# Moving the input-term products to VectorE and reordering the block stage of a graph-and-Mamba kernel on 8 cores

### Which function is being tuned?

```python
x = x + gnn(layernorm(x), adj)        # x: (2048, 256), adj: (2048, 2048)
x = x + ffn(layernorm(x))

def gnn(x, adj):
    a = adj + eye
    d = a.sum(1) ** -0.5
    return relu((d[:, None] * a * d[None, :]) @ x @ W.T + b)

def ffn(inputs):                      # D_MODEL 256, D_IN 512, N 16, DT_RANK 32, K 4, E 8
    x1 = mamba(rmsnorm(inputs)) + inputs
    return moe(rmsnorm(x1)) + x1      # softmax gate over 8 dense experts with SiLU

def mamba(x):
    xs, res = split(x @ W_in)
    u = silu(causal_conv4(xs) + conv_b)
    dt, B, C = split(u @ W_x)         # 32, 16, 16 columns
    delta = softplus(dt @ W_dt + b_dt)
    h = scan(h * exp(delta * A) + delta * u * B)
    y = (h * C).sum(-1) + u * Dp
    return (y * silu(res)) @ W_out
```

### Which lines change?

Four parts. (1) du and bu0 of every block are made by VectorE instead of GpSimd, and b0 alternates between two rows of SBUF. (2) The orders within a stage are new: on VectorE delta stands between graph rows and norms, then du, bu0 and the scan; on ScalarE softplus, the copy of b0 and the decay of block b-2 stand ahead of SiLU; on TensorE the transpose of unit b+2 stands ahead of the x projection, and the graph products are dealt out otherwise. (3) Newton's step of VectorE takes three instructions instead of four. (4) The three halo columns of the convolution are moved by GpSimd instead of VectorE.

```diff
--- before.py
+++ after.py
@@ -175,7 +175,7 @@
         wdt_high = shared_parts[:, 1536:1536 + DI]
         b2_sb = view(7184, D)[0:NE]
         preT = view(7184, CD, BL)
-        b0 = view(7696, BL)
+        b0_rows = (view(7696, BL), view(3600, BL))
         pre = view(8208, TB, D)
         xdbl = view(8720, BL)
 
@@ -525,33 +525,23 @@
                 pool.wait_ge(var_made, k + 1)
                 pool.tensor_tensor(qr[:, 0:n], q[:, 0:n], mhalf[:, 0:n], ALU.pow).then_inc(rooted, 1)
 
-            def make_du(b):
-                pool.wait_ge(delta_made, CI * (b + 1))
-                pool.wait_ge(u_made, CI * (b + 1))
-                pool.tensor_tensor(du(b), delta(b), u_buf[:, b % 2], ALU.mult).then_inc(du_made, 1)
-
-            def make_bu0(b):
-
-                pool.wait_ge(b0_kept, b + 1)
-                pool.wait_ge(du_made, b + 1)
-                if b:
-                    pool.wait_ge(scanned0, b)
-                pool.tensor_tensor(bu0, du(b), b0.unsqueeze(1).broadcast_to([P, CI, BL]), ALU.mult)\
-                    .then_inc(bu0_made, 1)
+            def move_halo(b):
+                pool.wait_ge(conv_done, CI * (b + 1))
+                pool.tensor_scalar(stage[:, :, 0:HALO], stage[:, :, BL:BL + HALO], vcol(V_HALO + b + 1),
+                                   None, ALU.mult).then_inc(halo_moved, 1)
 
             root_of_unit(0)
             root_of_unit(1)
             for b in range(NB):
-                if b >= 2:
-                    make_du(b - 2)
-                    make_bu0(b - 2)
-                if b + 2 < len(UNITS):
+                if b == OWN - 1:
                     root_of_unit(b + 2)
-            make_du(OWN - 1)
-            make_bu0(OWN - 1)
-            make_du(OWN)
+                if b < OWN:
+                    move_halo(b)
+                if b < OWN - 1:
+                    root_of_unit(b + 2)
 
             pool.wait_ge(gnn_done, NT)
+            pool.wait_ge(delta_made, CI * NB)
             pool.tensor_tensor(al1, a_late1, late1(delta(OWN)), ALU.mult).then_inc(al_made, 1)
             pool.tensor_tensor(al, a_late, late(delta(OWN)), ALU.mult).then_inc(al_made, 1)
             pool.wait_ge(r_made, 1)
@@ -808,7 +798,7 @@
 
 
                 due = min(NT * TB * b, len(later))
-                cuts = [at + 4, max(at + 13, due), max(at + 19, due), max(at + 24, due)]
+                cuts = [at + 3, max(at + 17, due), max(at + 19, due), max(at + 22, due)]
                 if b == OWN - 2:
 
                     cuts[3] = len(later)
@@ -819,15 +809,13 @@
                     dt_proj(b - 1)
                     first_b(b - 1)
                 gnn(cuts[0], cuts[1])
-                if b == OWN - 1:
+                if b < OWN:
                     turn(b + 2)
+                gnn(cuts[1], cuts[2])
                 x_proj(b)
                 if b == OWN - 1:
                     in_proj(OWN)
                     gate_proj()
-                gnn(cuts[1], cuts[2])
-                if b < OWN - 1:
-                    turn(b + 2)
                 gnn(cuts[2], cuts[3])
                 at = cuts[3]
             dt_proj(OWN)
@@ -1042,9 +1030,9 @@
 
             def keep_b0(b):
                 act.wait_ge(b0_done, b + 1)
-                if b:
-                    act.wait_ge(bu0_made, b)
-                act.activation(b0, ps[:, T_, 0:BL], ACT.Copy).then_inc(b0_kept, 1)
+                if b >= 2:
+                    act.wait_ge(bu0_made, b - 1)
+                act.activation(b0_rows[b % 2], ps[:, T_, 0:BL], ACT.Copy).then_inc(b0_kept, 1)
 
             keep_preT(0)
             act.wait_ge(halo_done, 1)
@@ -1072,12 +1060,18 @@
                 if b == OWN - 1:
                     keep_b0(b - 1)
                     keep_preT(b + 2)
+                if b:
+                    softplus(b - 1)
+                    if b != OWN - 1:
+                        keep_b0(b - 1)
+                if b >= 2:
+                    first_decay(b - 2)
                 for m in range(CI):
                     act.wait_ge(conv_done, CI * b + m + 1)
                     u = u_buf[:, b % 2, m, :]
                     act.activation(u, u, ACT.Silu, bias=vcol(V_CB + m)).then_inc(u_made, 1)
-                if b:
-                    softplus(b - 1)
+                if b < OWN - 1:
+                    keep_preT(b + 2)
                 act.wait_ge(xdbl_done, b + 1)
                 if b:
                     act.wait_ge(bc_saved, 16 * b)
@@ -1088,13 +1082,6 @@
                 act.activation(xdbl[0:XD, :], ps[0:XD, X_, 0:BL], ACT.Copy,
                                scale=vcol(V_XSCALE + b)[0:XD]).then_inc(xdbl_kept, 1)
                 act.activation(dt_parts[XD:P, :], ps[XD:P, X_, 0:BL], ACT.Copy).then_inc(dt_high, 1)
-                if b and b != OWN - 1:
-                    keep_b0(b - 1)
-                if b < OWN - 1:
-                    keep_preT(b + 2)
-                if b and b < OWN:
-                    first_decay(b - 1)
-
             act.wait_ge(pre_made, NT)
             for m in range(0, CI, 2):
                 act.wait_ge(z_done, m + 2)
@@ -1202,11 +1189,9 @@
 
                 me.did(dve.tensor_tensor(t, yv, yv, ALU.mult))
                 me.wait()
-                me.did(dve.tensor_tensor(t, t, v, ALU.mult))
-                me.wait()
-                me.did(dve.tensor_scalar(t, t, -0.5, 1.5, ALU.mult, ALU.add))
-                me.wait()
-                me.did(dve.tensor_tensor(yv, yv, t, ALU.mult))
+                me.did(dve.scalar_tensor_tensor(t, t, -0.5, v, ALU.mult, ALU.mult))
+                me.wait()
+                me.did(dve.scalar_tensor_tensor(yv, t, 1.5, yv, ALU.add, ALU.mult))
                 me.wait()
 
 
@@ -1287,6 +1272,18 @@
                     dve.scalar_tensor_tensor(delta(b)[:, m, :], bank4(DT_)[:, m, :], 0.0, sp[:, m, :],
                                              ALU.max, ALU.add, accum_out=tot[:, m, b:b + 1])\
                         .then_inc(delta_made, 1)
+
+            def make_du(b):
+
+                dve.wait_ge(delta_made, CI * (b + 1))
+                dve.tensor_tensor(du(b), delta(b), u_buf[:, b % 2], ALU.mult).then_inc(du_made, 1)
+
+            def make_bu0(b):
+
+                dve.wait_ge(b0_kept, b + 1)
+                dve.wait_ge(du_made, b + 1)
+                dve.tensor_tensor(bu0, du(b), b0_rows[b % 2].unsqueeze(1).broadcast_to([P, CI, BL]), ALU.mult)\
+                    .then_inc(bu0_made, 1)
 
             def conv(b):
                 at = [0] * CI
@@ -1305,10 +1302,6 @@
                                 at[i] = me.did(ins)
                             else:
                                 ins.then_inc(conv_done, 1)
-                if b < OWN:
-                    dve.wait_ge(conv_done, CI * (b + 1))
-                    dve.tensor_scalar(stage[:, :, 0:HALO], stage[:, :, BL:BL + HALO], vcol(V_HALO + b + 1),
-                                      None, ALU.mult).then_inc(halo_moved, 1)
 
             def first_state(b):
 
@@ -1351,12 +1344,14 @@
                 conv(b)
                 if b < OWN - 1:
                     graph_rows(b + 2)
-                    norms(b + 2)
-                if b == OWN:
-                    first_state(b - 2)
                 if b:
                     make_delta(b - 1)
-                if b >= 2 and b < OWN:
+                if b < OWN - 1:
+                    norms(b + 2)
+                if b:
+                    make_du(b - 1)
+                if b >= 2:
+                    make_bu0(b - 2)
                     first_state(b - 2)
                 split_dt(b)
 
@@ -1384,6 +1379,7 @@
             me.wait()
             me.did(dve.tensor_reduce(after[:, :], tot_after, AX, ALU.add))
             make_delta(OWN)
+            make_du(OWN)
             dve.wait_ge(delta_made, CI * NB)
 
             me.wait()
@@ -1405,6 +1401,7 @@
                                      AX, ALU.max))
             me.wait()
             dve.tensor_scalar(worst[:, :], worst[:, :], -1e30, None, ALU.max).then_inc(worst_made, 1)
+            make_bu0(OWN - 1)
             first_state(OWN - 1)
             dve.wait_ge(worst_turned, 1)
             me.did(dve.tensor_reduce(worst1[:, :], ps[0:1, 1, 0:P], AX, ALU.max))
@@ -1413,7 +1410,7 @@
             dve.tensor_scalar(flag[:, :], worst1[:, :], limit, None, ALU.is_gt).then_inc(flag_made, 1)
             dve.wait_ge(du_made, NB)
             dve.wait_ge(b0_kept, NB)
-            dve.tensor_tensor(bu0, du(OWN), b0.unsqueeze(1).broadcast_to([P, CI, BL]), ALU.mult)\
+            dve.tensor_tensor(bu0, du(OWN), b0_rows[OWN % 2].unsqueeze(1).broadcast_to([P, CI, BL]), ALU.mult)\
                 .then_inc(bu0_made, 1)
             dve.wait_ge(flag_made, 1)
             any_left = dve.value_load(flag[0:1, 0:1])
```

### What does the profiler show before the change?

The page is one execution under the profiler, slowest core; times in us unless marked ns, Lnnn a source line. Parts: engine busy times, 40 slices in busy tenths (PEclk is TensorE's granted clock), DMA queues, the critical chain, the costliest instruction groups (busy, mean ns, idle before and its releaser), DMA issues.

```text
span 362.6 us, 5415 instructions; the slowest of 8 cores (359.6 to 362.6 us)
## 1 busy us (share of the span) xinstructions
PE 293.5 (81%) x1504; PEld 252.8 (70%) x1504; DVE 247.5 (68%) x500; ACT 187.0 (52%) x345; POOL 128.1 (35%) x159
## 2 busy tenths in 40 slices
PE   0198996889998999989887979393525998899995
PEld 0187885668987888877776767272303887899995
DVE  1678899603437374797998978769499874287563
ACT  0476321111044477848385774547986181687450
POOL 1656677660101015151403224022258502955000
PEclk9999999999999999999999998696555999899999
DMA  7999999702001103020303021030000000000001
GB/s 175 208 348 350 334 347 336 278 0 94 24 2 50 71 5 118 18 104 0 120 1 121 0 82 40 0 119 2 5 0 2 1 1 0 2 3 0 2 3 33
DMA packets 6914, 30.78 MB, mean 85 GB/s; under 512 B 856, under 2 KB 1632, under 8 KB 4704
## 3 DMA queue, kind: packets, MB, share of 16 engines
q1 hardware_dynamic: 6448, 29.90, 24.5%
q10 hardware_dynamic: 432, 0.49, 1.0%
HBM read 29.86 MB, written 0.52 MB: 84 GB/s over the span
## 4 chain that ended last, share of the span: by engine, by line
PE 39%; DVE 21%; issue 11%; DMA 9%; SPq 9%; ACT 7%; POOL 3%; DVEq 1%; ACTq 0%; POOLq 0%
PE ps L64 13%; PE ps L650 12%; DMA arena<-adj_t 9%; PE ps L782 6%; SPq L442 5%; DVE shared L1320 5%; DVE shared L1302 5%; SPq L441 3%; PE ps L860 2%; PE ps L739 2%; DVE arena L1287 2%; POOL qr L526 2%; DVE xrow L1392 2%; ACT shared L1029 1%; DVE shared L1235 1%
## 5 line engine op out<-in xcount | busy, mean ns | idle before, releaser
L650 PE MATMUL ps<-zw,arena 128*128 128x256 f32 x512 | 120.6, 389 | 0.0
L650 PEld LDWEIGHTS ps<-zw,arena 128*128 128x128 f32 x512 | 98.0, 195 | 14.8 <-issue 1.7
L1302 DVE SCALAR_TENSOR_TENSOR shared<-shared,vec 128x256 f32<-128x256 f32 x96 | 38.8, 478 | 14.6 <-ACT shared L1070 14.5
L526 POOL TENSOR_TENSOR qr<-q,mhalf 128x4 f32<-128x4 f32 (+1 forms) x9 | 8.4, 937 | 86.4 <-DVE q L1265 86.4
L531 POOL TENSOR_TENSOR arena<-arena,shared 128x1024 f32<-128x1024 f32 x8 | 20.1, 2508 | 47.3 <-DVE arena L1287 47.3
L1235 DVE TENSOR_REDUCE shared<-arena 128x256 f32<-128x2048 f32 x8 | 29.7, 3711 | 5.3 <-DMA arena<-adj_t 5.3
L1320 DVE TENSOR_TENSOR_SCAN shared<-shared,carry 128x256 f32<-128x256 f32 x28 | 32.1, 1207 | 0.0
L64 PE MATMUL ps<-shared_parts,arena_parts 128*128 128x256 f32 x192 | 25.8, 294 | 0.9 <-DVE shared_parts L1496 0.9
L64 PEld LDWEIGHTS ps<-shared_parts,arena_parts 128*128 128x128 f32 x192 | 25.0, 203 | 0.9 <-issue 0.9
L739 PE MATMUL ps<-shared,win 128*128 128x256 f32 x112 | 25.3, 379 | 0.0
L64 PE MATMUL ps<-arena_parts,shared_parts 128*128 128x256 f32 x192 | 24.3, 283 | 0.0
(11 more groups left out here) (184 smaller groups left out, 525.7 us busy)
## 6 DMA issues: line engine op xcount, KB each, us to landing
arena<-adj_t SPq DMA_DIRECT2D x16, 1024.0 KB, 33.1
arena<-w SPq DMA_DIRECT2D x16, 512.0 KB, 4.1
xrow<-x SPq DMA_DIRECT2D x4, 512.0 KB, 10.2
win<-w_in SPq DMA_DIRECT2D x1, 1024.0 KB, 32.0
wout<-w_out SPq DMA_DIRECT2D x1, 512.0 KB, 27.2
shared<-gnn_wt ACTq DMA_DIRECT2D x1, 256.0 KB, 6.1
wx<-w_x SPq DMA_DIRECT2D x1, 256.0 KB, 29.6
shared<-w_dt SPq DMA_DIRECT2D x1, 256.0 KB, 27.9
```

The costliest lines, as they stand in the source:

```text
L526: pool.tensor_tensor(qr[:, 0:n], q[:, 0:n], mhalf[:, 0:n], ALU.pow).then_inc(rooted, 1)
L650: ins = pe.matmul(ps[:, GNN_BANK[k], i * D:(i + 1) * D], arena[t // TB][:, j, (t % TB) * P:(t % TB + 1) * P], zw[:, j, :], start=start, st ...
L1302: ins = dve.scalar_tensor_tensor(u, stage[:, i, j:j + BL], vcol(V_CW + TAPS * i + j), u, ALU.mult, ALU.add)
```

### How long did it take before?

| | |
|---|---|
| time, median of 3 | 365.72 us (365.67 to 366.63) |
| the profiled execution's own time | 364.11 us |
| its span, slowest core | 362.6 us |
| TensorE (PE) busy | 293.5 us (81%) |
| VectorE (DVE) busy | 247.5 us (68%) |
| ScalarE (ACT) busy | 187.0 us (52%) |
| GpSimd (POOL) busy | 128.1 us (35%) |
| mean granted TensorE clock, slowest core | 0.929 |

### What happened to the run time?

Run time went up by 4.2%.

The changed kernel takes 380.12 us (median of 4, 378.79 to 383.82) against 365.7 us: ratio 1.0418, 95% interval 1.0334 to 1.0502. It is slower, as forecast, but by 14.4 us and not by 6, and lies above the range.

The account below looks back on a forecast made before the run. VectorE was taken to set the pace from stage 2, the loop of norms, transpose, products and input projection stages 0 and 1. Terms -2.8 +2.8 +1.0 +6.3 -4 +3 gave +6.3 us, 372; predicted 371.5, between 364 and 378.

Parts of the forecast that it names:

- stages 4 and 5: TensorE's new graph-product dealing finishes units 6 and 7 late, sixteen products after unit 7: losses of 1.0 and about 6.3 us.
- The clock: Stage 5 on TensorE: loses more than 6.3 us if the clock falls after the gap; ten products took 6.17 us.
- the end: Last split comes after a scan and last du stands before the suffix sum: a loss of about 3 us.
- stage 6: ScalarE's softplus no longer follows the SiLU in this stage: a gain of about 4 us.
- stages 2 and 3: VectorE sets the pace; the split that ends the stage shortens without GpSimd's product beside it: gain about 1.4 us each.
- Stages 0 and 1: Between transpose and input projection now stand five products and the 1.73 us x projection: each loses about 1.4 us.
- The strongest way to the other side: VectorE's end 2 us shorter without GpSimd, stage 5 losing only 3: 363.7 us; faster overall had chance 0.22.

### Why was the prediction right in direction and wrong in size?

**The main cause of the loss is how the graph products are dealt to the stages.** These products are TensorE's filler work between the others, and VectorE waits for each finished unit of them. With 22 instead of 24 products a stage, the unit that VectorE normalises in stage 5 is ten products late, and sixteen are left behind it. With 24 a stage put back, and nothing else, the changed kernel took 367.25 us instead of 380.12: 12.9 of the 14.4 us. The prediction named this cause. It gave stages 4 and 5 1.0 and 6.3 us; core 7 shows 2.0 and 8.1 (20.6 to 22.6 us and 25.8 to 33.9). The mechanism was right, the terms too small by 2.8 us together. Two things were left out:

- The clock. The prediction allowed for a fall in words, but its sum had none. The kernel before had such a fall too, but it cost nothing: behind the transpose of stage 5 ten products took 6.17 us on core 7 and 4.48 us on core 4, whose clock stayed at 1.00, and the stage lasted 25.8 us on both.
- The parts of the change do not add. The dealing alone, in the orders of before, cost 4.5 us (370.21 us against 365.7). There stage 4 lasted 20.6 us because of a chain over the scan, and most of the lateness hid behind it: it rose to 21.1 us on six of eight cores. In the new orders that chain is gone: stage 4 takes 18.5 us with 24 products a stage and 22.6 with 22.

Beside the size of this term, three others failed, as told below: the end was put at +3 us and measured +6.8, stage 6 at -4 and measured -2.1, and in stages 2 and 3, where the gain was even larger than said, the reason was wrong.

**Stages 0 and 1.** Said: the x projection now stands between transpose and input projection and costs 1.4 us in each. Measured: 1.0 and 0.9 us on core 7, but 2.7 us in stage 0 on the cores where the clock fell. With the two products alone moved the stages took 17.3 and 17.6 us, and with 24 products dealt again in the changed kernel still 18.3 and 18.5, so neither of these makes the loss, and the trace has the 1.73 us of the x projection in this place. The step was right in kind; the transpose's new place was not run alone, and why it cost 0.7 us less than the projection lasts was not shown.

**Stages 2 and 3.** Said: a gain of 1.4 us each, since the split (VectorE's 32x256 subtraction behind the scans), which GpSimd had held up, closes the stage. Measured: 1.9 and 2.2 us, but the step failed in its reason. The split, over at 182.26 us of the span, stood beside a second chain that the prediction did not read: scan, carry, ScalarE's decay of 1.7 us, its copies, conv at 182.60. With the two products alone on VectorE the split took 0.41 us instead of 2.5 and stages 2 to 4 became longer, 21.3 us, and the kernel 368.06 us. With the decay taken off that chain as well they took 18.8 us, and the kernel 363.06 us, ratio 0.9922 (0.9893 to 0.995). The gain of the change in these stages is that of the move and of ScalarE's new order together. The prediction also missed that the scans had been slowed by GpSimd: four took 4.72 us beside its product and 2.68 us without.

**Stage 6.** Said: a gain of 4 us, since softplus no longer follows the SiLU. Measured: 2.1, and the reason given is not what gained it. With the decay of block 5 put back at the end of this stage, and softplus still ahead of the SiLU in it, the stage took 19.2 us: 1.6 of the 2.1 us had only been moved into stage 7. The prediction left out what then closes the stage. The SiLU now stands behind softplus and decay, and TensorE starts the x projection 9.6 us after the conv, where it started 4.1 us after it; the last block's input projection and ScalarE's copies follow, and the next conv waits 2.66 us for these. Timelines of core 7, kernel before and changed kernel:

```profile
233.10 3.75 PE L759 MATMUL ps<-shared,wx 128*128 128x256 f32 x8 [3.56 <-ACT shared L1078]
```

```profile
245.03 3.75 PE L749 MATMUL ps<-shared,wx 128*128 128x256 f32 x8 [8.77 <-ACT shared L1072]
```

At the full clock this projection takes 1.89 us; since it took 3.75 us in both kernels, its clock is no part of the difference.

**The end.** Said: a loss of 3 us from the last split behind a scan and from du ahead of the suffix sum. Measured: 5.1 us up to the test (`worst`) and 1.7 us behind it. This is the term missed most, by 3.8 us, and its first reason was not the right one. On core 7 the scan and its copy were over at 269.3 us, and the split started at 270.9, after 1.57 us of waiting for ScalarE's copies of the x projection. The first part of the loss comes from the order of stage 7: softplus and decay ahead of the last SiLU put that projection late, and the last softplus 20.0 us after the conv, against 13.6 us before. With stage 7 alone in its old order it came after 14.9 us, and the stretch was 27.2 us again, exactly that of before, with du still on VectorE; so du ahead of the sum was no net loss, as the suffix scans beside it took 3.5 us and not 5.6. In the new order ScalarE waited 2.9 us for a dt projection behind the gate projection, and TensorE waited 8.1 us for the SiLU. Its x projection then took 3.75 us at half the clock, but so it did in this stage of the kernel before. The 1.7 us behind the test come with the products: on core 7 every kernel that has them on VectorE shows 34.2 us, the two without them 32.4 and 32.5. VectorE there makes one product (1.39 us) ahead of a scan that starts right away in the kernel before, and TensorE, which before had no wait, waits 1.4 us for the result:

```profile
285.56 1.39 DVE L1285 TENSOR_TENSOR shared<-arena,shared 128x1024 f32<-128x1024 f32 x1
...
287.12 5.65 DVE L1313 TENSOR_TENSOR_SCAN shared<-shared,carry 128x256 f32<-128x256 f32 x4 [0.17 <-DVE shared L1285]
...
302.63 1.97 PE L848 MATMUL ps<-wout,win 128*128 128x256 f32 x8 [1.37 <-DVEq L1433]
```

(timeline of the changed kernel, core 7).

**The sum.** The changes of core 7's stretches are +1.9 (stages 0 and 1), -4.1 (2 and 3), +2.0, +8.1, -2.1, +5.1 and +1.7, together 12.6 us, where the prediction had +2.8, -2.8, +1.0, +6.3, -4 and +3. The time is that of the slowest core, which lost more: core 4, the slowest of the changed kernel's profiled execution, lost 15.3 us along the same stretches, 1.7 us more than core 7 in stage 0 and 0.7 more in stage 4, where its clock had fallen as well. The strongest way to the other side, an end 2 us shorter without GpSimd beside it, did not happen: the scans did become shorter, but the order of stage 7 and the products took more.

Its chance of 0.70 for slower went the right way. The range, up to 378 us, was too narrow for a sum of six terms, one of which left out the clock's price, while three (stages 2 and 3, stage 6, the end) rested on something that did not hold up the stage.

### What carries over to other kernels?

When a fixed budget of filler work is dealt over stages, count where each piece that another engine waits for is finished, and count again after every change of order: a shorter stage uncovers lateness that a longer one hid. Before crediting a shortened instruction, look for a second chain that ends within half a microsecond of it; here the split ended 0.3 us before the conv, and a chain through ScalarE ended right before it. Moving work out of a stage is a gain only if the stage that receives it has room: 1.6 of the 2.1 us gained in stage 6 came back in stage 7. A term that opens a wait of several microseconds on TensorE should carry the clock's price too, if no other chain hides it.

The products on VectorE paid only together with a later decay: alone they took the kernel before from 365.7 to 368.06 us, with ScalarE's decay made one block later as well it took 363.06 us. The shorter Newton step and the moved halo columns were not run alone.

### What did the runs show of the hardware?

A wide product of GpSimd (128x1024, 2.4 to 2.6 us) holds up what VectorE does beside it by some 2 us, in all three cases here: four scans of 256 columns took 4.72 us beside it and 2.68 us without, four products of 128x256 with a column factor 3.76 and 1.67 us, and the 32x256 subtraction 2.53 us, until GpSimd was done, and 0.41 us. The Trainium skill ("GPSIMD Engine Reference", "Specifications") has the two engines share their SBUF interfaces, with contention for VectorE instructions with two SBUF inputs; all of these have two, and the trace agrees.

The same wait can cost the clock on one core and not on another. In stage 0 TensorE waited 3.0 us on both cores below; core 4 (first row) then had a granted clock of 0.65 and core 7 (second row) 1.00. Windows view of the changed kernel, each over 116.4 to 121.3 us (busy us by engine, granted clock, DMA share, GB/s):

```profile
116.40:121.30 4.90, 4.90 (x18) 4.04 (x19) 0.00 (x0) 0.84 (x2) 0.00 (x0) 0.65 0.00 0
```

```profile
116.40:121.30 4.90, 4.90 (x25) 4.31 (x24) 0.41 (x1) 1.89 (x5) 0.00 (x0) 1.00 0.08 17
```

Core 4 did 18 instructions in that stretch and core 7 25, and stage 0 took 20.0 us on the one and 18.3 us on the other.
